# Layer 0's expert weights loaded in two parts, and the order of work in layer 1's last batches

## The chip, the cores and the metric

The kernel runs on one core of a Trainium2 chip. The metric is the device time of one execution in microseconds (us). The core has TensorE (matrix products, with its weight loads shown apart as PEld), VectorE (DVE), ScalarE (ACT), GpSimd (POOL) and SyncE (SP), which here only issues DMAs.

## What is computed

Two transformer layers over 8 sequences of 256 tokens of 128 features. Layer 0 is gated linear attention with 16 heads, then a mixture of a shared and 16 routed experts, of which each token uses 8. Layer 1 is linear attention with softmaxes over 8 heads, then a sparse mixture of 8 experts of width 512, of which each token uses 2. Both parts of both layers stand behind a normalisation with a scale and shift from a condition vector, and are added with a gate.

```python
# layer 0, experts: x is (8, 256, 128), 16 routed experts of width 128
gates = jnp.einsum('bsd,ed->bse', x, gate_w)
scores = jax.nn.sigmoid(gates)
_, inds = jax.lax.top_k(scores + expert_bias, 8)
h = jax.nn.silu(hg) * hu            # hg, hu: products with w_gate, w_up
ye = jnp.einsum('bsei,edi->bsed', h, w_down)
y = jnp.einsum('bsed,bse->bsd', ye, combine) + shared
# layer 1, attention, per head
q = jax.nn.softmax(q, axis=-2) * SCALE
k = jax.nn.softmax(k, axis=-1)
context = jnp.einsum('bhdn,bhen->bhde', k, v)
out = jnp.einsum('bhde,bhdn->bhen', context, q) @ Wo + bo
# layer 1, sparse experts
top_vals, top_idx = jax.lax.top_k(flat_x @ W_router + b_router, 2)
final_output += (relu(flat_x @ W1[e] + b1[e]) @ W2[e] + b2[e]) * w[:, None]
```

## The kernel before

The kernel is written engine by engine: each engine has its own program, in order, and the programs meet in semaphores. There is no planner; the order of the work is the order of the lines. Products of float32 precision are split into rounded high and low parts (names ending in H and L), three products for one.

**Layer 0's experts** (about 310 to 485 us). The tokens are four groups g of 512. Expert x uses place u = x % 2 of FW, FWH and FWL. FW holds its gate, up and down weights; `high` (ScalarE, L937) rounds gate and up into FWH, `low` (GpSimd, L701) writes the rest into FWL. Per group TensorE makes the gate and up products (`expert_products`), ScalarE writes SIL (`gate_step`, L1042), VectorE multiplies SIL with the up product into HB (`hidden`, L1456), TensorE makes the down product of the group before (`expert_down`, which reads FW's down part), and VectorE adds it to ACC (L1431 for the first expert, L1444 for later ones). Experts 0 and 1 come in the order of `FIRST`, in which the last batch of layer 0's attention ends: its normalisation (`modulate`, L999), its routing (`router_exp`, L1007; `batch_route`, `batch_choose`, L1354 to L1376) stand between the groups. From expert 2 on a loop runs over pairs of experts. SP reloads a place with `reload` (L600 to L604), which waits for `low` of the old expert and for its last down product, and is issued only after x_done and two loads for layer 1 (L606 to L608):

```python
def reload(x, u):
    sp.wait_ge(s_fw_lo, x + 1)
    sp.wait_ge(filled[5], use(x, NG - 1) + (base2[5] + 1))
    sp.dma_start(FW[:, u, :, :], ...).then_inc(s_fw[u], 16)
```

ScalarE runs `high(2, 0)` after n == 5 of `FIRST`, and after n == 7 it rounds layer 1's weights into WLH (L1063); GpSimd then writes WLL (L790) ahead of `low(2, 0)`.

**Layer 1's attention** (about 500 to 637 us). The batches b = 0 to 7 are software-pipelined: while batch b ends (`tail`), the projections of batch b + 1 (`proj`) and the normalisation and routing of batch b - 1 (`norm`) run. Batch 7 has no projections. In a batch VectorE works on the query and key softmaxes (L1502 to L1568), XH, the normalised rows (`batch_normed`, L1338), MS (L1579), QS (L1511), the reduction of slots (`reduce_slots`, L1516 to L1530), the residual (L1593 to L1600) and the routing (`take_route`, L1535 to L1550). GpSimd computes, in this order, BRS, the reciprocal deviations of batch b - 1 (`batch_deviations`, L737 and L738), the running counts of batch b - 2 (`running`), QN for batch b + 1 (L860), then for batch c = b - 2 the slots SLOT, where each token's row goes for its two experts (`make_slots`, L515 and L516), and the two routing weights in XD (L843 to L845, from EX, which ScalarE writes at L1082), and at last four scatters (`send`, L833; two choices times two tiles of 128 tokens) that put the rows into expert_rows in device memory:

```python
if key >= 2:
    slots(b - 2)
    pool.wait_ge(emptied[copied[b - 2][0]], copied[b - 2][1])
    send(b - 2, (0, 1))
```

For batch 7 VectorE already makes weights and slots (L1613 to L1622). TensorE fills gaps with `keep_busy`: products of IDN with WLR into a bank that nobody reads, 512 columns wide, four ahead of batch 7's `ctx`, one each ahead of `m` and `y`, then 4, 1, 1 and 9 after the batches. SP waits for all scatters (L653) before it loads the first rows (L644) of the **sparse experts**, 39 blocks of 128 rows (about 640 to 711 us).

## Time and profile before

| what | us |
|---|---|
| median of 3 runs (lowest to highest) | 734.76 (734.65 to 735.14) |
| the profiled execution | 736.03 |
| its span, first to last instruction | 734.0 |
| TensorE busy in it | 672.6 (92%) |
| VectorE, ScalarE, GpSimd busy | 475.4, 359.3, 257.9 |
| mean granted TensorE clock, of full speed | 0.971 |

The profile is of one execution, whose own time stands in the table beside its span. A busy TensorE is not TensorE at its peak: products are pipelined, and a product at the lower clock counts as busy for longer. The timeline gives start and length of each instruction, in us from the span's start; in brackets stands how long its engine was idle before it and whose event ended that. Merged lines (x8) give the time from the first to the end of the last. PEclk is the granted clock as a share of full speed.

### The profile page before, as it was taken

What the parts mean: (1) busy time and instruction counts of PE and PEld (TensorE: products, weight loads), DVE (VectorE), ACT (ScalarE), POOL (GpSimd) and SP (SyncE); (2) the same over time, 40 slices, a digit from 0 to 9 for tenths busy, and PEclk for the clock granted to TensorE, in tenths of its full rate; (3) what the DMA queues carried; (4) which work ended last, traced back from release to release, by engine and by line L of the source; (5) the groups of instructions that cost most, each with busy time, mean ns of one, the idle gap of its engine ahead of it and who ended that gap; (6) DMA issues with size and microseconds to landing.
All of it is one profiled execution on the core that took longest, in us unless ns stands there. A gap on an engine that the chain in (4) does not pass through costs nothing.

```text
span 734.0 us, 15022 instructions
## 1 busy us (share of the span) xinstructions
PE 672.6 (92%) x4773; PEld 559.4 (76%) x4773; DVE 475.4 (65%) x1385; ACT 359.3 (49%) x882; POOL 257.9 (35%) x391
## 2 busy tenths in 40 slices
PE   5789999999999999996999999997999988999990
PEld 4667877777777777775888888865898875599990
DVE  6545455656556565674777777786787873357764
ACT  3666575746574757442222222226666561066550
POOL 4222333434243324242000000054147666546660
PEclk9999999999999999996999999999999999799995
DMA  9155434334343434110000000004122300212225
GB/s 323 40 183 143 108 91 106 106 92 105 90 104 90 104 91 125 35 58 11 22 21 21 21 21 21 21 1 133 47 95 74 129 15 30 55 52 74 70 58 179
DMA packets 44746, 58.10 MB, mean 79 GB/s; under 512 B 3464, under 2 KB 38568, under 8 KB 42392
## 3 DMA queue, kind: packets, MB, share of 16 engines
q1 hardware_dynamic: 42424, 52.78, 25.4%
q0 software_dynamic: 2272, 4.69, 1.9%
q8 instruction: 27, 0.44, 0.2%
q14 instruction: 23, 0.19, 0.1%
HBM read 37.79 MB, written 15.47 MB: 73 GB/s over the span
## 4 chain that ended last, share of the span: by engine, by line
PE 63%; DVE 11%; ACT 8%; issue 8%; POOL 6%; DMA 3%; ACTq 0%; DVEq 0%; SPq 0%; POOLq 0%
PE bank L1704 61%; POOL expert_rows L833 4%; ACT DB L972 3%; ACT Q L943 1%; ACT SQ L985 1%; DVE XH L1179 1%; DVE PB L1287 1%; DMA OT<-wmod 1%; DMA HTB<-HT 1%; DVE TMP L1312 1%; PE bank L1872 1%; PE bank L2129 1%; ACT KT L1075 1%; POOL BRS L738 1%; DVE ST L1166 1%
## 5 line engine op out<-in xcount | busy, mean ns | idle before, releaser
L1287 DVE TENSOR_TENSOR PB<-bank,DB 128x512 f32<-128x512 f32 x96 | 61.9, 686 | 75.3 <-PE bank L1704 71.7
L1704 PE MATMUL bank<-HTB,WAH 128*128 128x256 f32 x512 | 103.0, 297 | 5.4 <-ACT Q L943 3.9
L1704 PEld LDWEIGHTS bank<-HTB,WAH 128*128 128x128 f32 x512 | 79.0, 189 | 22.5 <-ACT Q L943 7.8
L1704 PE MATMUL bank<-HT,FWH 128*128 128x512 f32 x272 | 92.7, 422 | 3.4 <-POOL FWL L701 3.4
L972 ACT ACTIVATE DB<-NR,NC 128x256 f32<-128x256 f32 (+1 forms) x256 | 93.4, 446 | 0.2 <-DVE PB L1287 0.2
L1042 ACT ACTIVATE SIL<-bank 128x512 f32<-128x512 f32 x68 | 40.4, 598 | 106.3 <-PE bank L1704 106.3
L1704 PEld LDWEIGHTS bank<-FW,HB 128*128 128x128 f32 x544 | 73.2, 197 | 11.5 <-DVE HB L1456 5.2
L1444 DVE SCALAR_TENSOR_TENSOR ACC<-bank,COMB,ACC 128x128 f32<-128x128 f32 x256 | 72.1, 345 | 14.4 <-PE bank L1704 10.9
L1704 PE MATMUL bank<-FW,HB 128*128 128x128 f32 x544 | 74.4, 281 | 4.3 <-DVE HB L1456 2.7
L1704 PE MATMUL bank<-HTB,WAL 128*128 128x256 f32 x256 | 72.1, 282 | 0.0
L1456 DVE TENSOR_TENSOR HB<-SIL,bank 128x512 f32<-128x512 f32 x68 | 46.7, 687 | 28.8 <-ACT SIL L1042 17.7
L701 POOL TENSOR_TENSOR FWL<-FW,FWH 128x256 fp32r<-128x256 f32 x17 | 12.4, 734 | 139.0 <-ACT FWH L937 139.0
L893 POOL DMA_INDIRECT result_rows<-YB,XB x39 | 43.2, 1108 | 37.7 <-DVE YB L1665 37.1
L1704 PE MATMUL bank<-Q,KG 64*128 64x128 f32 (+1 forms) x512 | 54.6, 343 | 0.7 <-ACT TO L943 0.7
L1704 PEld LDWEIGHTS bank<-HT,FWH 128*128 128x128 f32 x272 | 47.2, 194 | 10.4 <-issue 3.7
L1704 PE MATMUL bank<-HT,FWL 128*128 128x512 f32 x136 | 55.0, 404 | 0.0
L943 ACT ACTIVATE TO<-bank 128x512 f32<-128x512 f32 x32 | 19.1, 598 | 70.2 <-PE bank L1704 70.2
L1704 PE MATMUL bank<-PB,V 128*64 128x128 f32 (+1 forms) x512 | 52.2, 335 | 0.0
L722 POOL TENSOR_TENSOR HS<-SQ 128x512 f32<-128x512 f32 x16 | 20.6, 1291 | 88.1 <-ACT SQ L985 88.0
L1704 PEld LDWEIGHTS bank<-Q,KG 64*128 64x128 f32 x512 | 37.7, 186 | 16.6 <-issue 15.2
L1704 PEld LDWEIGHTS bank<-HTB,WAL 128*128 128x128 f32 x256 | 48.4, 189 | 0.0
L1154 ACT ACTIVATE HF<-bank,WS 128x128 f32<-128x128 f32 x124 | 35.4, 369 | 23.5 <-PE bank L1704 23.5
(239 smaller groups left out, 1411.4 us busy)
## 6 DMA issues: line engine op xcount, KB each, us to landing
NR<-decay_scratch SPq DMA_DIRECT2D x16, 1024.0 KB, 6.1
expert_rows<-FILL SPq DMA_DIRECT2D x16, 585.0 KB, 8.7
WALL<-w_ffn SPq DMA_DIRECT2D x8, 514.0 KB, 3.7
HTB<-HT SPq DMA_DIRECT2D x16, 256.0 KB, 2.5
FW<-w_ffn SPq DMA_DIRECT2D x17, 192.0 KB, 2.4
XB<-expert_rows SPq DMA_DIRECT2D x39, 65.0 KB, 1.9
GB<-gate_scratch SPq DMA_DIRECT2D x2, 1024.0 KB, 5.0
YK<-result_rows SPq DMA_DIRECT2D x4, 512.0 KB, 5.1
```

What stands on the lines that cost most here:

```text
L701: nc.gpsimd.tensor_tensor(FWL[:, u, :], FW[:, u, 0:2, :].rearrange("p k n -> p (k n)"), FWH[:, u, :].bitcast(F32), ALU.subtract).then_inc( ...
L722: nc.gpsimd.tensor_tensor(HS[:, hh, :], SQ[:, 0, :], SQ[:, 1, :], ALU.add).then_inc(s_hsum, 1)
L833: nc.gpsimd.indirect_dma_start(expert_rows[:, :], bass.IndirectOffsetOnAxis(ap=SLOT[:, c, k, t:t + 1], axis=0), XD[:, c, k, t, :].bitcast( ...
L893: nc.gpsimd.indirect_dma_start(result_rows[:, :], bass.IndirectOffsetOnAxis(ap=XB[:, k, t, D + 1:D + 2].bitcast(U32), axis=0), YB[:, k, t, ...
L943: nc.scalar.activation(out_, bank[k][:, :], func, scale=scale).then_inc(emptied[k], 1)
L972: a = nc.scalar.activation(DB[:, par, e, wide * x_:wide * x_ + wide], NR[:, hh, h, at:S], ACT.Exp, scale=-1.0, bias=NC[:, c, bass.ds(b, 1) ...
L1042: nc.scalar.activation(SIL[:, k, :], bank[k][:, :], ACT.Silu).then_inc(emptied[k], 1)
L1154: a = nc.scalar.activation(HF[:, j % n, f, :], bank[k][:, BLOCK * h:BLOCK * h + BLOCK], ACT.Relu, bias=weights_of(j)[:, 2 * FT * P + f:2 * ...
L1287: nc.vector.tensor_tensor(PB[:, par, e, :], bank[first + e][:, :], DB[:, par, e, :], ALU.mult).then_inc(emptied[first + e], 1)
L1444: a = nc.vector.scalar_tensor_tensor(v, bank[k][:, D * t:D * t + D], COMB[:, GT * g + t, bass.ds(x, 1)], v, ALU.mult, ALU.add)
L1456: nc.vector.tensor_tensor(HB[:, k, :], SIL[:, k, :], bank[2 + k][:, :], ALU.mult).then_inc(emptied[2 + k], 1)
L1704: return nc.tensor.matmul(out_, lhsT, rhs, start=start, stop=stop, **kw)
```

## The change

Loads: FW is loaded in two DMAs with a semaphore each, the gate and up parts (`reload_up`, counted in s_fw) and the down part (`reload_down`, counted in s_fwd). `reload_up` waits only for `low` of the old expert, and the first two are issued ahead of the wait for x_done; `reload_down` waits for the old expert's last down product. TensorE waits for s_fwd before the second group of each expert.

Order at the start of layer 0's experts: `modulate` stands after the fourth SIL instead of the third, `high(2, 0)` after the seventh instead of the sixth, and `low(2, 0)` and `low(3, 1)` ahead of WLL.

Layer 1's batches: GpSimd's weights (`weigh_slots`) stand ahead of QN and the slots behind it. For batches 5, 6 and 7 VectorE makes slots and weights. GpSimd issues half of batch 4's scatters in batch 6, and after the batches the rest with the deviations of batches 6 and 7 between them. The unread products ahead of `ctx`, `m` and `y` of batch 7 are 2, 2 and 1 of 256 columns; after the batches they are 6, 0 and 1 of 256, and the last 9 are as before.

```diff
         s_fw = [sem(f"s_fw{k}") for k in range(2)]
+        s_fwd = [sem(f"s_fwd{k}") for k in range(2)]
...
-        def make_slots(eng, chain, c):
...
-            par = c % 2
-            chain(eng, eng.tensor_tensor(SLF[:, par, 1, :], SLA[:, par, :], SLF[:, par, 0, :], ALU.subtract))
-            chain(eng, eng.tensor_copy(SLOT[:, c, :, :], SLF[:, par, :, :]))
...
             for k in range(2):
-                sp.dma_start(FW[:, k, :, :], w_ffn0[k]).then_inc(s_fw[k], 16)
+                sp.dma_start(FW[:, k, 0:2, :], w_ffn0[k][:, 0:2, :]).then_inc(s_fw[k], 16)
+                sp.dma_start(FW[:, k, 2, :], w_ffn0[k][:, 2, :]).then_inc(s_fwd[k], 16)
...
-            def reload(x, u):
+            def reload_up(x, u):
...
                 sp.wait_ge(s_fw_lo, x + 1)
+                sp.dma_start(FW[:, u, 0:2, :], w_ffn0[bass.ds(x + 2, 1)][:, :, 0:2, :].rearrange("o p k n -> p (o k) n")).then_inc(s_fw[u], 16)
...
+            def reload_down(x, u):
...
                 sp.wait_ge(filled[5], use(x, NG - 1) + (base2[5] + 1))
-                sp.dma_start(FW[:, u, :, :], w_ffn0[bass.ds(x + 2, 1)].rearrange("o p k n -> p (o k) n")).then_inc(s_fw[u], 16)
...
+                sp.dma_start(FW[:, u, 2, :], w_ffn0[bass.ds(x + 2, 1)][:, :, 2, :].rearrange("o p n -> p (o n)")).then_inc(s_fwd[u], 16)
...
+            reload_up(0, 0)
+            reload_up(1, 1)
...
             sp.dma_start(WO1[:, :, :], wo1).then_inc(s_wl_raw, 16)
-            reload(0, 0)
-            with sp.Fori(0, E0 // 2 - 1) as i:
-                reload(2 * i + 1, 1)
-                reload(2 * i + 2, 0)
+            reload_down(0, 0)
+            reload_down(1, 1)
+            reload_up(2, 0)
+            reload_down(2, 0)
+            with sp.Fori(0, E0 // 2 - 2) as i:
+                reload_up(2 * i + 3, 1)
+                reload_down(2 * i + 3, 1)
+                reload_up(2 * i + 4, 0)
+                reload_down(2 * i + 4, 0)
...
             nc.gpsimd.tensor_tensor(RUN[:, 0, :], START[:, :], IDN[:, 0:1].to_broadcast([P, E1]), ALU.mult).then_inc(s_const, 1)
+            low(2, 0)
+            low(3, 1)
...
             nc.gpsimd.tensor_tensor(WLL[:, :, :], WLR[:, :, :], WLH[:, :, :].bitcast(F32), ALU.subtract).then_inc(s_wl_lo, 1)
-            with pool.Fori(1, E0 // 2) as i:
+            with pool.Fori(2, E0 // 2) as i:
...
-            def slots(c):
...
-                pool.wait_ge(s_red, c + 1)
-                make_slots(nc.gpsimd, link_pool, c)
+            def weigh_slots(c):
...
+                if c:
+                    pool.wait_ge(s_slots, c + 1)
...
                 link_pool(pool, nc.gpsimd.tensor_tensor(weight_of(c, 0), DEN[:, :], MONE[:, :], ALU.pow))
-                nc.gpsimd.tensor_tensor(weight_of(c, 1), EX[:, par, :], weight_of(c, 0), ALU.mult).then_inc(s_slots, 1)
+                link_pool(pool, nc.gpsimd.tensor_tensor(weight_of(c, 1), EX[:, par, :], weight_of(c, 0), ALU.mult))
...
+            def slots(c):
...
+                pool.wait_ge(s_red, c + 1)
+                par = c % 2
+                link_pool(pool, nc.gpsimd.tensor_tensor(SLF[:, par, 1, :], SLA[:, par, :], SLF[:, par, 0, :], ALU.subtract))
+                nc.gpsimd.tensor_copy(SLOT[:, c, :, :], SLF[:, par, :, :]).then_inc(s_slots, 1)
...
                 if norm:
+                    copied[b - 1] = (U.bank((key, "ht")), U.done((key, "ht"), i))
+                if norm and proj:
                     batch_deviations(3, b - 1, 1 - u)
-                    copied[b - 1] = (U.bank((key, "ht")), U.done((key, "ht"), i))
-                if key >= 2:
+                if key >= 2 and proj:
                     running(b - 2)
+                    weigh_slots(b - 2)
...
                                                 ALU.mult).then_inc(s_qn, 1)
-                if key >= 2:
+                if key >= 2 and proj:
...
                     pool.wait_ge(emptied[copied[b - 2][0]], copied[b - 2][1])
-                    send(b - 2, (0, 1))
+                    send(b - 2, (0,) if b == 6 else (0, 1))
...
             batch(7, U_p3[7], 0, 7, 1, True, False, True)
+            batch_deviations(3, 6, 0)
+            running(5)
+            send(4, (1,))
+            pool.wait_ge(emptied[copied[5][0]], copied[5][1])
+            send(5, (0,))
             batch_deviations(3, 7, 1)
+            send(5, (1,))
             running(6)
-            slots(6)
...
                     mean_squares(16, U_p1[16], 0, 1)
-                if n == 2:
+                if n == 3:
...
                     router_exp(16, U_p1[16], 0, 1)
-                if n == 5:
+                if n == 6:
...
+            def make_slots(c, par):
...
+                dve.wait_ge(s_red, c + 1)
+                dve.wait_ge(s_slots, c + 1)
+                link(dve, nc.vector.tensor_tensor(SLF[:, par, 1, :], SLA[:, par, :], SLF[:, par, 0, :], ALU.subtract))
+                nc.vector.tensor_copy(SLOT[:, c, :, :], SLF[:, par, :, :]).then_inc(s_slots, 1)
...
+            def make_weights(c, par):
...
+                dve.wait_ge(s_ex, c + 1)
+                link(dve, nc.vector.tensor_scalar(DEN7[:, :], EX[:, par, :], 1.0, None, ALU.add))
+                link(dve, nc.vector.reciprocal(weight_of(c, 0), DEN7[:, :]))
+                nc.vector.tensor_tensor(weight_of(c, 1), EX[:, par, :], weight_of(c, 0), ALU.mult)
...
                                                 ALU.mult).then_inc(s_kmax, 1)
+                if key == 7:
+                    make_weights(5, 1)
...
                     reduce_slots(key, U, i, b - 2, u)
+                    make_slots(5, 1)
...
             batch_normed(3, 7, 1)
+            make_weights(6, 0)
             reduce_slots(8, U_p3[8], 0, 6, 0)
+            make_slots(6, 0)
             take_route(8, U_p3[8], 0, 7, 1)
-            dve.wait_ge(s_ex, 8)
-            link(dve, nc.vector.tensor_scalar(DEN7[:, :], EX[:, 1, :], 1.0, None, ALU.add))
-            link(dve, nc.vector.reciprocal(weight_of(7, 0), DEN7[:, :]))
-            nc.vector.tensor_tensor(weight_of(7, 1), EX[:, 1, :], weight_of(7, 0), ALU.mult)
+            make_weights(7, 1)
...
             reduce_slots(9, U_p3[8], 0, 7, 1)
-            dve.wait_ge(s_red, 8)
-            dve.wait_ge(s_slots, 8)
-            link(dve, nc.vector.tensor_tensor(SLF[:, 1, 1, :], SLA[:, 1, :], SLF[:, 1, 0, :], ALU.subtract))
-            nc.vector.tensor_copy(SLOT[:, 7, :, :], SLF[:, 1, :, :]).then_inc(s_slots, 1)
+            make_slots(7, 1)
...
-            def expert(x, u):
+            def expert(x, u, loads):
...
                     expert_products(x, u, g)
+                    if g == 1:
+                        pe.wait_ge(s_fwd[u], loads)
...
             pe.wait_ge(s_fw_lo, 2)
+            pe.wait_ge(s_fwd[0], 16)
+            pe.wait_ge(s_fwd[1], 16)
...
             with pe.Fori(0, E0 // 2 - 1) as i:
-                expert(2 * i + 2, 0)
-                expert(2 * i + 3, 1)
-            expert(E0, 0)
+                expert(2 * i + 2, 0, 16 * i + 32)
+                expert(2 * i + 3, 1, 16 * i + 32)
+            expert(E0, 0, 16 * (E0 // 2 + 1))
...
                     if not proj:
-                        keep_busy(U_p3[8], 3, 4)
+                        keep_busy(U_p3[8], 3, 2, WLR[:, 0, 0:S])
...
                     if not proj:
-                        keep_busy(U_p3[8], 3, 1)
+                        keep_busy(U_p3[8], 3, 2, WLR[:, 0, 0:S])
...
                     if not proj:
-                        keep_busy(U_p3[8], 3, 1)
+                        keep_busy(U_p3[8], 3, 1, WLR[:, 0, 0:S])
...
-            keep_busy(U_f, 5, 4)
+            keep_busy(U_f, 5, 6, WLR[:, 0, 0:S])
...
             rank(8, U_p3[8], 0, 6, 0)
-            keep_busy(U_f, 5, 1)
             route1(8, U_p3[8], 0, 7, 1)
-            keep_busy(U_f, 5, 1)
+            keep_busy(U_f, 5, 1, WLR[:, 0, 0:S])
```

## Rows read from the trace of the kernel before

**Rows 1.** The waits of TensorE over the run: us in total, times, longest us.
```profile
PE bank L1872 <- DVE XH L1338: 5.9, 5, 3.3
...
PE bank L1704 <- POOL FWL L701: 3.4, 1, 3.4
```

**Rows 2.** The timeline from 324 us: start, us, engine, line, operation, tiles, [idle before <- releaser].
```profile
324.87 0.56 ACT L999 ACTIVATE H<-bank,MODT 128x256 f32<-128x256 f32 x1 [3.67 <-PE bank L1872]
...
327.85 1.13 PE L1704 MATMUL bank<-FW,HB 128*128 128x128 f32 x8 [1.62 <-DVE ACC L1431]
...
334.37 0.34 DVE L1359 RECIPROCAL SCORE<-LEFT 128x32 f32<-128x32 f32 x1
...
336.77 0.19 DVE L1376 TENSOR_TENSOR COMB<-LEFT,TOTAL 128x32 f32<-128x32 f32 x1
338.03 0.42 ACT L937 ACTIVATE FWH<-FW 128x256 fp32r<-128x256 f32 x1 [6.56 <-DMA FW<-w_ffn]
...
339.71 2.07 PE L1704 MATMUL bank<-FW,HB 128*128 128x128 f32 x8 [2.71 <-DVE HB L1456]
...
340.87 3.42 POOL L790 TENSOR_TENSOR WLL<-WLR,WLH 128x1536 fp32r<-128x1536 f32 x1 [15.04 <-ACT WLH L1063]
...
345.23 1.22 PE L1704 MATMUL bank<-HT,FWH 128*128 128x512 f32 x2 [3.44 <-POOL FWL L701]
```

**Rows 3.** Stretches after the first stall: length, busy of PE, PEld, DVE, ACT, POOL, PEclk, DMA.
```profile
329.00:330.00 1.00, 1.00 (x6) 0.82 (x7) 1.00 (x5) 0.61 (x2) 0.00 (x0) 0.72 0.00 0
330.00:335.00 5.00, 5.00 (x24) 4.33 (x23) 2.64 (x11) 1.47 (x2) 0.00 (x0) 0.71 0.00 0
```

**Rows 4.** The timeline of two further groups of expert 2: first weight load of each.
```profile
351.96 0.30 PEld L1704 LDWEIGHTS bank<-HT,FWH 128*128 128x128 f32 x2
...
354.26 0.30 PEld L1704 LDWEIGHTS bank<-HT,FWH 128*128 128x128 f32 x2
```

**Rows 5.** Stretches between the same product of successive batches, layer 1's attention.
```profile
541.66:553.97 12.31, 12.16 (x94) 11.22 (x94) 10.56 (x41) 8.21 (x23) 7.19 (x11) 1.00 0.25 82
567.57:581.08 13.51, 12.59 (x94) 11.23 (x94) 10.63 (x40) 7.93 (x22) 9.04 (x16) 1.00 0.51 171
```

**Rows 6.** Groups of instructions, 548.7 to 603.1: count, busy, mean ns, idle before, releaser.
```profile
L860 POOL TENSOR_TENSOR QN<-QE,QS 128x512 f32<-128x512 f32 x8 | 8.2, 1042 | 9.1 <-DVE QS L1512 9.1
...
L1338 DVE TENSOR_SCALAR XH<-X,BMV,BRS 128x128 f32 x8 | 2.4, 343 | 7.0 <-POOL BRS L738 7.0
```

**Rows 7.** The timeline of the last batches, from 603 us on.
```profile
603.75 3.70 PE L1704 MATMUL bank<-WLR,IDN 128*128 128x512 f32 x8 [1.17 <-ACT KT L1075]
604.16 1.11 POOL L833 DMA_INDIRECT expert_rows<-XD,SLOT  x1 [1.09 <-ACT KT L1075]
...
615.39 1.22 POOL L833 DMA_INDIRECT expert_rows<-XD,SLOT  x1 [0.79 <-POOL XD L845]
...
620.71 0.72 POOL L738 TENSOR_TENSOR BRS<-BRS,MHALF 128x2 f32<-128x2 f32 x1
...
622.12 0.44 PE L1872 MATMUL bank<-IDN,XH 128*128 128x128 f32 x2 [3.33 <-DVE XH L1338]
...
626.61 1.09 POOL L833 DMA_INDIRECT expert_rows<-XD,SLOT  x1 [0.79 <-POOL XD L845]
...
635.57 0.96 POOL L833 DMA_INDIRECT expert_rows<-XD,SLOT  x1 [0.30 <-issue]
```

**Rows 8.** The timeline of SP's queue, 299 to 310 us.
```profile
306.37 0.37 SPq L593 DMA_DIRECT2D expert_rows<-FILL  x1
```

**Rows 9.** The DMA issues by tile: count, KB each, median us to landing.
```profile
FW<-w_ffn SPq DMA_DIRECT2D x17, 192.0 KB, 2.4
```

**Rows 10.** The timeline of GpSimd between two slots and the scatters of a batch.
```profile
574.44 0.19 POOL L516 CAST SLOT<-SLF 128x4 uint32<-128x4 f32 x1
...
575.87 0.20 POOL L845 TENSOR_TENSOR XD<-EX,XD 128x2 f32<-128x2 f32 x1
```

**Rows 11.** The first 20 us of the sparse experts: stretch and its busy times.
```profile
640.00:660.00 20.00, 19.84 (x176) 19.55 (x176) 10.97 (x34) 12.21 (x44) 8.21 (x8) 1.00 0.25 64
```

## The prediction, made before the result was known

> **What bounds the kernel now.** I read the waits of TensorE first, because the page shows it busy for 92% of the span: what can be won is where it stands, runs at the lower clock, or is not what the end waits for. Its waits name two places that this change touches [rows 1]: one wait of 3.4 us for FWL, and five waits, together 5.9 us, for XH.
>
> The timeline at the start of layer 0's experts shows the first place [rows 2]. Three stalls follow one another. SIL of the fourth group stands on ScalarE behind modulate, which waits 3.67 us for TensorE's transposes; the products down of that group then start 1.62 us late. Next, the rounded copy FWH of expert 2 waits 6.56 us for its load, with two SIL behind it; the products stall 2.71 us. Then low(2) stands on GpSimd behind the 3.42 us subtraction WLL, and expert 2 starts 3.44 us late. Each stall also costs clock. After the first, the granted clock is at its lower level, 1.2 GHz of 2.4, for 0.56 us of one stretch and 2.9 us of the next: means 0.72 and 0.71, where 0.5 is the lower level [rows 3]. After the second, eight products take 2.07 us instead of 1.13 [rows 2]. From then on a group of experts takes 2.30 us [rows 4], and TensorE does not stand again in this stage.
>
> The second place is layer 1's attention, batch by batch. From product to the same product of the next batch the one batch without scatters behind it took 12.31 us, a later one 13.51 [rows 5]; the two others measured the same way took 13.60 and 13.51. The groups of that stretch say why [rows 6]: VectorE stands 7.0 us in four batches before XH, waiting for GpSimd's deviations, which are queued behind the four scatters of a batch; GpSimd itself stands 9.1 us before QN. So the work goes in a circle: scatters, deviations, XH, QS, QN, slots, weights, scatters. After the last batch the circle opens into a line: the sixteen scatters of batches 4 to 7 run from 604.16 to 635.57, with TensorE waiting 3.33 us for XH among them [rows 7], and the sparse experts start behind the last one.
>
> The sums are made against the profiled execution: 736.03 us, its span 734.0. The median shown is 734.76, so 1.27 comes off at the end.
>
> **Start of layer 0's experts.** Removed are 1.62 + 1.73 (half of 0.56 + 2.9 at the lower clock) + 2.71 + 0.94 (2.07 less 1.13) + 3.44. Expert 2's first two groups take 6.73 us from 345.23 to 351.96 and would take 4.59 at the later rhythm [rows 2, 4]: another 2.14. Together 12.58.
>
> What makes this possible: the gate and up parts now wait only until low(0) and low(1) are done, which was at the kernel's start, so their loads are issued behind the last fill at about 307 us [rows 8] and lie there 20 us before they are read. SP's queue has nothing urgent behind them. high(2) moves behind one more SIL and finds its data; low(2) and low(3) go ahead of WLL. WLL then waits for expert 2's third group, and layer 1 needs it only after this stage. modulate still runs when its transposes come; the SIL that moved ahead of it has its bank filled a microsecond earlier.
>
> What is late next is VectorE. batch_choose takes 2.59 us, from 334.37 to the end of 336.77's row [rows 2], and stands ahead of the HB that the down products of (1,2) read. TensorE would come to these at 333.6 (337.0 less 1.62 and 1.73). VectorE's queue comes forward by 1.6 to 3.35 us, so choose ends between 333.6 and 335.4, HB 0.7 later, and TensorE stands 0.7 to 2.5 us. I take 1.4, and since this resembles the stall of 1.62, also its 1.73 of clock: 3.1 back. Net **-9.5**; ends -7.5 (stall 2.5 and 2.6 of clock) and -11.9 (0.7, no clock lost).
>
> In the loop each expert adds one DMA on SP and one wait on TensorE, for the down part before its second group. That load is issued when the expert two before is finished, a whole expert (four groups, 9.2 us) before it is read; 192 KB lands in 2.4 us [rows 4, 9]. I cost it at nothing; if the cover were gone it is the rival below. A wait itself I also cost at nothing: the first group of an expert has two today and keeps the 2.30 us. The skill speaks against the split. The Trainium skill, DMA: Bandwidth & Descriptors, Rules for kernel authors, says to join small transfers, since at 64 KB and less one pays mostly overhead. No row here has this transfer alone; by that rule the second DMA costs about as much again, which the sum need not count while it is hidden.
>
> **Batches in the loop.** GpSimd's three weight instructions run today between SLOT's end at 574.63 and 576.07, so 1.44 us [rows 10]; they move ahead of QN, into the 2.27 us (9.1 / 4) in which GpSimd stands anyway. EX, which they read, is written at the batch's start. Scatters, deviations and XH come 1.44 us earlier, VectorE's idle 1.75 us (7.0 / 4) before XH shrinks by that, and the circle of 13.51 becomes 12.07. TensorE then bounds it at the 12.3 of [rows 5]. Four times 1.2 less some friction: **-4.6**. Ends: -2.6, TensorE's own waits for XH here (5.9 less 3.3) [rows 1], and -5.8 (4 x 1.44).
>
> **The last batches.** Times in this part are those of before, without the shifts above. The first scatter of batch 4 comes at about 602.4 instead of 604.16. Ahead of the values' products in batch 7 the unread products shrink from 3.70 us (four of 512 columns [rows 7]) to a quarter of that, so slots of batch 5 come from VectorE at about 610.5. GpSimd's line is then: 15 steps of 1.28 us between scatters ((635.57 - 626.61) / 7 [rows 7]), that is 19.2; two deviations of about 1.0 (0.72 for the power, the rest the sum before it), two counts of about 0.6, four restarts after computing at 0.5 over an ordinary gap (0.79 less 0.30), about 1.8 of waiting for slots and statistics: 7.0, less 0.2 of gaps counted twice. The last scatter starts at 602.4 + 19.2 + 6.8 = 628.4 instead of 635.57: **-7.2**. The rest of VectorE's new work, some five short instructions a batch, lies beside scatters. Ends: -5.2 (each of two waits 1 us longer) and -9.0 (no waits at all).
>
> **Back comes** clock at the start of the sparse experts. The nine long unread products ahead of it are unchanged but start some 10 us earlier and end before the rows arrive; TensorE then stands about 2.7 us. After the 2.71 us stall it went on at the lower clock, and the next groups lost 2.14 [rows 2, 4]. In this stage TensorE is busy 19.84 of 20 us [rows 11], so a loss is not hidden: **+1.7**, ends 0 and +3.5.
>
> The sum: -9.5 - 4.6 - 7.2 + 1.7 = -19.6, from 736.03 to 716.4, and **715.2** for the median. Own range 711 to 719.5.
>
> **Rivals.**
> - The clock falls already in batch 7, because the unread products are shorter there. For it: the lower clock came after a stall of only 1.62 us [rows 2, 3], and XH's wait of 3.33 led to slow products too. Against: the gaps I expect up to batch 7's last product are below 0.3 us. Price: about 7 us of small products at half speed, some of it beside scatters, +5: 720. Chance 0.15. By the Trainium skill, TensorE: Matmul & The Clock Gate, Part 1, the throttled state is the default and activity releases it, which makes shorter products a risk; the trace agrees, with a clock of 0.71 after the first stall.
> - Neither restart costs clock: +1.73 and +1.7 fall away, 711.8. The short stall of 1.4 may be too short. Chance 0.12.
> - The change does not do what it says for the reload: high(2) still waits, because something holds the new loads on SP until the old place. Then the 2.71 and 3.44 stay mostly: 721. SP's last issue before, at 306.37 [rows 8], speaks against it. Chance 0.05.
> - Slower: the down parts arrive late in the loop. TensorE would stand at each of fifteen experts for up to a load, 2.4 us [rows 9], 36 us in all: 751. It decides once the issue comes later than 2.4 us before the second group, where I count 9.2. Chance 0.04.
> - It all but cancels: 0.02.
>
> **How the numbers follow.** My forecast has 0.62. The range takes in the first three rivals and most of the ends: 709.5 to 723. A measurement of this kernel tells about 0.2%, 1.5 us, from no change. Faster by more than that is 0.94 (forecast and first three rivals), same 0.02, slower 0.04.
>
> **What would show it.** Right: FW's loads near 307 us, FWH without a wait for DMA, expert 2's first group about 9 us earlier, one stall of 1 to 2 us ahead of it with batch_choose as its cause; batches of 12.3 us with no wait for XH; the sixteen scatters in 26 us; a lower clock in the first microseconds of the sparse experts. Wrong: a wait for a DMA of FW in the loop, batches still above 13 us with a wait moved to another tile, or scatters that wait for SLOT from VectorE.

## The result, and the profile after

The kernel after takes 710.1 us, the median of 4 runs (709.8 to 711.2), against 734.7 before: a ratio of 0.9657, 95% interval 0.9639 to 0.9675. That is 24.6 us less, and 5.1 us below the 715.2 forecast. The profiled execution took 709.94 us, its span is 708.1; before it was 734.0. The direction was right; the size was short by a fifth, and the time lies just below the forecast's own range of 711 to 719.5.

The page of the kernel after: first line, row of TensorE, and the granted clock in 40 slices.

```profile
span 708.1 us, 15056 instructions
...
PE 656.4 (93%) x4773; PEld 552.0 (78%) x4773; DVE 475.4 (67%) x1395; ACT 358.9 (51%) x882; POOL 254.7 (36%) x381
...
PEclk9999999999999999999999999999999999999995
```

TensorE runs 4773 products as before, in 16.2 us less busy time (672.6 before). Of this, 7.0 us are in the unread products, many of which are narrower now (27.6 us instead of 34.6). Products at the lower clock count as busy for longer, so the other 9.2 us are a first sign that clock came back, and not waits alone. The waits of TensorE that belong to the change, as in [rows 1]:

```profile
PE bank L2168 <- issue: 1.8, 1, 1.8
PE bank L1740 <- DVE HB L1479: 1.5, 1, 1.5
PE bank L1908 <- DVE XH L1361: 0.8, 1, 0.8
```

The wait for FWL is gone, the waits for XH fell from 5.9 us to 0.8, and the wait for HB is 1.5 us instead of the 2.71 of [rows 2]. New are 1.8 us ahead of the sparse experts. The timeline of after at the start of layer 0's experts, against [rows 2]:

```profile
306.79 0.62 SPq L599 DMA_DIRECT2D FW<-w_ffn  x1
...
331.09 0.41 ACT L960 ACTIVATE FWH<-FW 128x256 fp32r<-128x256 f32 x1
...
331.57 0.73 POOL L708 TENSOR_TENSOR FWL<-FW,FWH 128x256 fp32r<-128x256 f32 x1 [5.76 <-ACT FWH L960]
...
334.17 0.19 DVE L1399 TENSOR_TENSOR COMB<-LEFT,TOTAL 128x32 f32<-128x32 f32 x1
334.28 0.69 DVE L1479 TENSOR_TENSOR HB<-SIL,bank 128x512 f32<-128x512 f32 x1
...
335.02 1.16 PE L1740 MATMUL bank<-FW,HB 128*128 128x128 f32 x8 [1.48 <-DVE HB L1479]
```

FW is loaded at 306.79, FWH waits for no DMA, and one stall is left, 1.48 us, behind the last instruction of batch_choose (COMB) and the HB queued after it. The products behind that stall take 1.16 us, full speed.

Layer 1's batches, from a product to the same product of the next batch (length, busy PE, PEld, DVE, ACT, POOL, PEclk, DMA share, GB/s), against [rows 5], and the scatters and unread products of the last ones, against [rows 7]:

```profile
528.64:540.96 12.32, 12.16 (x94) 11.22 (x95) 10.54 (x41) 8.21 (x23) 8.42 (x13) 1.00 0.29 92
...
553.28:565.93 12.65, 12.16 (x94) 11.22 (x94) 10.87 (x42) 8.08 (x23) 9.33 (x17) 1.00 0.53 183
```

```profile
584.59 1.12 POOL L842 DMA_INDIRECT expert_rows<-XD,SLOT  x1 [0.79 <-POOL SLOT L861]
...
593.63 0.96 POOL L842 DMA_INDIRECT expert_rows<-XD,SLOT  x1 [2.34 <-DVE SLOT L1560]
...
602.56 9.67 PE L1740 MATMUL bank<-WLR,IDN 128*128 128x512 f32 x18
...
609.90 0.95 POOL L842 DMA_INDIRECT expert_rows<-XD,SLOT  x1 [0.30 <-issue]
...
614.04 0.30 PE L2168 MATMUL bank<-IDN,XB 128*128 128x128 f32 x1 [1.81 <-issue]
```

Three of four batches now take TensorE's own 12.3 us, the fourth 12.65. The sixteen scatters take 25.3 us (584.59 to 609.90) instead of 31.4. Between matching points of the two traces the 25.9 us of span come from six places:

| place | forecast | measured |
|---|---|---|
| start of layer 0's experts, to expert 2's second group | -9.5 | -11.2 |
| rest of layer 0's experts | 0 | -0.2 |
| passage to layer 1, one clock fall of before missing | none | -1.6 |
| batches, to the unread products of batch 7 | -4.6 | -4.6 |
| from there to the last scatter | -7.2 | -8.1 |
| last scatter to the end | +1.7 | -0.2 |

Clock is in three of the rows. After its stall at 335 us the kernel after lost none. At 510 us the trace of before shows a fall to the lower clock; at the same products the trace of after shows none. The sparse experts started at full clock.

### The profile page after: what moved, and what is told of

Same layout as the page of the kernel before. It is cut to its first block, busy times and chain, and to the rows that moved or that the text cites. A ratio compares the mean times of both kernels' runs of the same rounds, so it can differ in the third digit from the quotient of the medians.

```text
span 708.1 us, 15056 instructions
## 1 busy us (share of the span) xinstructions
PE 656.4 (93%) x4773; PEld 552.0 (78%) x4773; DVE 475.4 (67%) x1395; ACT 358.9 (51%) x882; POOL 254.7 (36%) x381
## 4 chain that ended last, share of the span: by engine, by line
PE 69%; DVE 12%; ACT 9%; issue 5%; DMA 3%; POOL 2%; ACTq 0%; DVEq 0%; SPq 0%; POOLq 0%
PE bank L1740 66%; ACT DB L995 3%; ACT Q L966 1%; POOL expert_rows L842 1%; ACT SQ L1008 1%; DVE QM L1525 1%; DVE XH L1202 1%; DVE PB L1310 1%; PE bank L1908 1%; DMA OT<-wmod 1%; DMA HTB<-HT 1%; PE bank L2168 1%; DVE QE L1526 1%; DVE TMP L1335 1%; DVE ST L1189 1%
## 5 line engine op out<-in xcount | busy, mean ns | idle before, releaser
L1740 PE MATMUL bank<-HT,FWH 128*128 128x512 f32 x272 | 90.9, 415 | 0.0
L1740 PEld LDWEIGHTS bank<-FW,HB 128*128 128x128 f32 x544 | 70.9, 191 | 8.1 <-DVE HB L1479 1.9
L1740 PE MATMUL bank<-FW,HB 128*128 128x128 f32 x544 | 71.9, 275 | 1.5 <-DVE HB L1479 1.5
```

Source lines behind the costliest of these rows:

```text
L1740: return nc.tensor.matmul(out_, lhsT, rhs, start=start, stop=stop, **kw)
```

## Experiments

The first three runs decide between two theories. Theory A: the three parts add up as forecast, and the extra gain is clock, because a short stall need not bring the lower clock. Theory B: each short stall costs clock, as the forecast had it, and an edit gave more than its term. Each later run has its own A and B, told in what was expected of it. All differences to before are between medians of runs on one chip.

### The three parts alone

**e1_loads** is before with the loads and the order at the start of layer 0 (`reload_up`, `reload_down`, `s_fwd`, `modulate`, `high(2)`, `low(2)`, `low(3)`), **e2_weigh** is before with `weigh_slots` ahead of QN for batches 0 to 4, **e4_tail** is before with the edits of the last batches alone.

```diff
 # e2_weigh, against before
                     running(b - 2)
+                    if proj:
+                        weigh_slots(b - 2)
...
-                    slots(b - 2)
+                    (place_slots if proj else slots)(b - 2)
```

> The kernel before with the loads in two parts and the new order at the start of layer 0's experts, and nothing of layer 1. Theory A (the parts add up, and a stall of about 1.5 us need not bring the lower clock): 11.2 us less at the start, as between the two traces, and 1.5 us less at the passage to layer 1, where the trace of before has the lower clock from 510.3 to 513.5 us and the trace of after has none; 12.5 to 13 us in all, about 722 us. Theory B (the forecast's: the stall behind batch_choose costs clock whenever it comes, and what was missing from the forecast came from layer 1's edits): 9.5 us less, about 725.3 us, with a granted clock near 0.7 behind the stall.

> The kernel before with the weights of batches 0 to 4 ahead of QN on GpSimd, and nothing else. Theory A: the circle of scatters, deviations and XH falls below TensorE's own 12.3 us; four batches lose 1.2 us each, 4.6 us in all, about 730.2 us, and TensorE's waits for XH in the loop go from 2.6 us to under 1. Theory B (GpSimd's scatters bound it all the same, since the weights only move on the same queue): under 2 us, over 733 us, with the waits for XH still there.

> The kernel before with the edits of the last batches alone: deviations between the scatters, slots and weights of batches 5 and 6 on VectorE, shorter unread products. The loop's batches keep their weights behind the slots. Theory A (the line of sixteen scatters sets the end): the sixteen scatters take about 24 us instead of 31.8; 8 us less, about 726.7 us. Theory B (the line gains only where the loop's weights move too): 5.2 us or less, over 729.5 us. The sum of this run, the loads alone and the weights alone against the whole change (24.6 us between the medians) tells whether the parts are independent: 12.7 + 4.6 + 8 = 25.3.

Measured against 735.46: e1_loads 723.59, 11.9 less (ratio 0.9838, 0.9816 to 0.9861); e2_weigh 730.51, 4.95 less (0.994, 0.9917 to 0.9964); e4_tail 724.96, 10.5 less (0.9856, 0.9833 to 0.9878). Theory A each time: e1_loads has the stall of 1.48 us and no lower clock behind it; e2_weigh has lost every wait for XH but one of 3.3 us in the last batches; e4_tail's scatters take 23.3 us, from 602.45 to 625.79. (My "24 instead of 31.8" was counted from TensorE's unread products; from the first scatter before took 31.4.) The parts sum to 27.3 us, 1.7 to 2.7 more than the whole change gave in its two series; each of the three intervals is some 1.7 us wide to either side, so the medians show no dependence. Between the same points of the traces the parts are independent: the start of layer 0's experts gives 11.3 us in e1_loads and in after, the loop's batches 4.6 in e2_weigh and in after, the last batches 8.1 in e4_tail and in after. (e4_tail has no 2 us wait for SLOT of batch 5, but its first scatter of batch 4 comes 0.4 us behind the start of the unread products in batch 7, in after 1.6 us ahead of it; the last one comes 23.8 us behind that start in both.)

These runs held the finding that matters most. e2_weigh and e4_tail have layer 0 exactly as before, with the same stall at 328 us, and yet they reach the second group of expert 2 1.9 and 2.0 us ahead of the trace of before. Windows behind it (columns as above), e2_weigh first, then e4_tail:

```profile
328.00:330.00 2.00, 2.00 (x16) 1.86 (x16) 2.00 (x7) 0.78 (x3) 0.00 (x0) 1.00 0.00 0
330.00:332.00 2.00, 2.00 (x14) 1.79 (x13) 0.79 (x3) 1.46 (x2) 0.00 (x0) 1.00 0.00 0
```

```profile
328.00:330.00 2.00, 1.99 (x15) 1.91 (x16) 2.00 (x6) 0.78 (x3) 0.00 (x0) 1.00 0.03 8
330.00:332.00 2.00, 2.00 (x15) 1.77 (x14) 0.79 (x4) 1.62 (x2) 0.00 (x0) 1.00 0.00 0
```

Where the trace of before shows 0.72 and then 0.71 [rows 3], both show 1.00. So the 1.73 us that the forecast read as the price of a 1.62 us stall belonged to one execution and not to the code. The place at 510 us says the same. These are the products behind ScalarE's KE, first in before, then in after, with a stall equal to 0.01 us:

```profile
509.53 1.17 PE L2014 MATMUL bank<-IDN,KE 128*128 128x128 f32 x8 [1.94 <-ACT KE L1107]
510.36 0.78 PE L1704 MATMUL bank<-WLH,HTB 128*128 128x512 f32 x1
```

```profile
498.08 1.06 PE L2054 MATMUL bank<-IDN,KE 128*128 128x128 f32 x8 [1.95 <-ACT KE L1130]
498.90 0.48 PE L1740 MATMUL bank<-WLH,HTB 128*128 128x512 f32 x1
```

The next product takes 0.78 us at the lower clock and 0.48 at the upper.

### Taking the clock apart

**e6_modulate** puts one line of after back; **e5_wide** gives after the unread products of before; **e14_fill** is e5_wide with three more long ones ahead of the sparse experts.

```diff
 # e6_modulate
-                if n == 3:
+                if n == 2:
                     modulate(0, 16, U_p1[16], 0, 7, 1)
 # e5_wide, at ctx; m, y and those after the batches likewise
-                        keep_busy(U_p3[8], 3, 2, WLR[:, 0, 0:S])
+                        keep_busy(U_p3[8], 3, 4)
 # e14_fill, beyond e5_wide
-            keep_busy(U_f, 5, 9)
+            keep_busy(U_f, 5, 12)
```

> The kernel after with modulate back at its old place on ScalarE, behind the third SIL, so that the products down of the fourth group come late again (1.62 us in the trace of before). Theory A (whether a stall of 1.5 to 2 us brings the lower clock differs from one execution to the next: two kernels whose layer 0 is that of before had the same stall of 1.62 us at full clock): the stall is there, and the stall behind batch_choose shrinks by as much, because VectorE has gained that time; between no change and 1.6 us more against after, and nothing more. Theory B (the forecast's: such a stall costs clock each time): 1.7 us on top, over 3 us more than after, with a granted clock near 0.7 behind it.

> The kernel after with the unread products of the last batches at their old width (512 columns, and as many as before). Theory A (they stand on the line ahead of the slots of batches 5 and 6, since the scatters wait 2.3 us for the slots of batch 5 in the trace of after): 3 us more, about 713 us, most of it ahead of batch 5's scatters. Theory B (the forecast's rival: the short ones cost clock, as the granted clock is at its lower level from 602.8 to 606 in the trace of after): the long ones win that back, 1 us more or no change, with a granted clock of 1 there.

> The kernel after with the wide unread products of the last batches (as in the run e5_wide) and three more of the long ones ahead of the sparse experts: 2.7 us more of them at full speed, into the 3.41 us in which TensorE stood there in e5_wide. Theory A (the forecast's step: an idle TensorE starts the sparse experts at the lower clock): the idle time falls to 0.8 us, the sparse experts start at full clock, and the 3 to 3.6 us by which they lasted longer in e5_wide come back; about 713 us. Theory B (the sparse experts of e5_wide lasted longer for another reason, as the rows' arrival): no change against e5_wide, 716.4 us, or slower by what the added products delay.

e6_modulate: 712.05 (against before 0.9684, 0.9664 to 0.9704), some 2 us above after, between the two theories and with intervals that overlap. Its profile has the stall of 1.62 us, 0.63 left behind batch_choose, and this time the lower clock:

```profile
330.00:332.00 2.00, 2.00 (x7) 1.62 (x7) 0.16 (x2) 1.15 (x2) 0.00 (x0) 0.50 0.00 0
```

So one stall of 1.62 us brought the lower clock in before and e6_modulate and not in e2_weigh and e4_tail. Counting over the traces of all 14 kernels, stalls of 1.2 to 2.1 us with full clock before them (the first at layer 0's experts, but for e15_low's, which runs into a longer one; the one at KE; the one ahead of the sparse experts): 4 of 28 were followed by the lower clock. The count leaves out a stall of 1.5 us at 46 us, behind which all 14 kept the clock. Stalls of 2.7 us and more, without the one at the start of the run and, in before, e2_weigh and e4_tail, the second of two close together: 10 of 10. That is a count, and no reason why the four fell. That unchanged code loses more clock in one execution than in another, eleven executions of before on one chip show: those with a mean clock of 0.977 or 0.978 took 731.8 to 734.7 us, those with 0.970 to 0.974 took 735.3 to 737.7, and only one stands apart (737.1 at 0.979).

e5_wide: 716.42 (0.9742, 0.9719 to 0.9765), about 6 us above after, where theory A said 3. It has full clock in the last batch and at the long unread products, and is slower all the same. These products take 7.97 us instead of after's 9.67 and end before the rows arrive, TensorE stands 3.4 us, and the sparse experts start at half speed; its timeline, and its windows there:

```profile
605.47 7.97 PE L1740 MATMUL bank<-WLR,IDN 128*128 128x512 f32 x18
616.85 0.99 PE L2169 MATMUL bank<-IDN,XB 128*128 128x128 f32 x2 [3.41 <-issue]
```

```profile
618.00:620.00 2.00, 2.00 (x10) 2.00 (x11) 0.17 (x1) 0.04 (x1) 0.00 (x0) 0.50 0.55 123
620.00:622.00 2.00, 2.00 (x12) 2.00 (x10) 0.29 (x1) 1.28 (x5) 0.00 (x0) 0.50 0.00 0
```

From the first rows to the end it takes 97.65 us (714.5 - 616.85), after 94.06 (708.1 - 614.04): 3.6 us more, with a mean clock of 0.62 in the first 8 us of it. The other 2.8 (616.85 against 614.04) come with the wider products ahead of the slots of batch 5, whose scatter waits 4.92 us instead of 2.34.

e14_fill: 713.22 (0.9697, 0.9663 to 0.9731), 3.2 us under e5_wide, theory A. TensorE stands 0.59 us, the clock stays up, and from the first rows to the end it takes 94.2 us (711.7 - 617.47):

```profile
617.47 0.30 PE L2169 MATMUL bank<-IDN,XB 128*128 128x128 f32 x1 [0.59 <-issue]
```

```profile
619.00:621.00 2.00, 2.00 (x20) 2.00 (x19) 0.58 (x2) 1.49 (x6) 0.00 (x0) 1.00 0.43 102
```

So an idle TensorE ahead of the sparse experts does cost what the forecast feared. The price differs: e1_loads and e2_weigh stand there nearly as long as e5_wide,

```profile
626.99 0.30 PE L2148 MATMUL bank<-IDN,XB 128*128 128x128 f32 x1 [3.39 <-issue]
```

```profile
632.68 0.77 PE L2146 MATMUL bank<-IDN,XB 128*128 128x128 f32 x2 [2.98 <-issue]
```

and take 95.7 and 95.5 us from there to the end, 1.6 and 1.4 more than after, with a mean clock of 0.79 in the first 8 us.

The kernel after escapes the price because its clock falls earlier, at 602.7 us, and the eighteen unread products that start there take 9.67 us instead of 7.97, so TensorE then stands 1.81 us and no longer. This is no accident of one trace: all nine kernels with the narrower unread products (after, e4_tail, e6_modulate, e7_choose, e8_one, e12_rank, e13_best, e15_low, e16_again) lose clock around that place with no stall of over 0.8 us in the 10 us before; e5_wide and e14_fill, which differ from after in the unread products alone, do not. In the nine the eighteen products take 9.5 to 10.8 us, TensorE stands 0 to 1.8 us, and the sparse experts take 93.9 to 94.3 us. The windows of after, from the eighteen products to the sparse experts:

```profile
604.00:606.00 2.00, 2.00 (x3) 0.67 (x2) 1.86 (x5) 0.00 (x0) 1.50 (x2) 0.50 0.11 35
...
615.00:618.00 3.00, 3.00 (x29) 3.00 (x29) 0.87 (x3) 1.92 (x8) 0.00 (x0) 1.00 0.39 91
```

### Which edit at layer 0's start does the work

**e8_one** is after with the reload in one piece, behind its two old waits; ScalarE's and GpSimd's order stay new. **e15_low** is after with the old order on GpSimd alone. **e7_choose** is after with batch_choose behind the HB that waited for it, and cut in two around the next HB.

```diff
 # e8_one, on SP
             sp.wait_ge(x_done, B)
...
-            reload_down(0, 0)
-            reload_down(1, 1)
...
+            reload(0, 0)
 # e15_low, on GpSimd
-            low(2, 0)
-            low(3, 1)
             pool.wait_ge(s_wl_hi, 1)
...
-            with pool.Fori(2, E0 // 2) as i:
+            with pool.Fori(1, E0 // 2) as i:
 # e7_choose, on VectorE: (1,) ends with match_replace; hidden writes HB
-            batch_choose(7, 1)
             hidden(1, 2, 1)
             first_expert(3)
+            batch_choose(7, 1, (1,))
             hidden(1, 3, 1)
+            batch_choose(7, 1, (2,))
```

> The kernel after with the reload in one piece behind its two old waits; the order moves on ScalarE and GpSimd stay. Theory A (the 11.2 us of the start come from the early loads, and the moved low and high only follow them): FWH of expert 2 waits for its load again, TensorE stands for it about 3 us and for low(2) 1 to 2 us more, the lower clock falls behind it as in every trace with the 2.7 us stall so far; 6 to 9 us more than after, about 717 to 719 us. Theory B (the order alone gives most of it): under 3 us more.

> The kernel after with low(2) and low(3) behind WLL on GpSimd again, as before; the loads in two parts, high(2) and modulate as after. The run with the reload in one piece was as fast as after, so that the order moves alone seem to suffice. Theory A (the order of low ahead of WLL carries the start of expert 2): low(2) ends at about 341 us instead of 332.3, expert 2 starts 5 us later, and a stall of that length brings the lower clock; 5 to 9 us more than after. Theory B (early loads or early low do it, each alone): under 2 us more.

> The kernel after with batch_choose cut in two on VectorE, the second half behind the next HB. Theory A (the stall of 1.48 us at 335.0 us of the trace of after has batch_choose as its cause): the HB comes 1.2 to 1.3 us earlier, the stall shrinks to 0.2 to 0.3 us, and the time falls by 1.2 to 1.5 us against after. Theory B (something else is late right behind it, as the weighted sums that empty the banks): the stall stays or moves by one group, under 0.5 us.

e8_one: 711.3 (0.969, 0.9662 to 0.9717; single runs 709.8 to 714.0). Theory A fell. The profiled execution, one of the two fast ones, is as fast as after (span 707.8):

```profile
334.40 0.42 ACT L947 ACTIVATE FWH<-FW 128x256 fp32r<-128x256 f32 x1 [3.39 <-DMA FW<-w_ffn]
...
334.58 1.16 PE L1727 MATMUL bank<-FW,HB 128*128 128x128 f32 x8 [1.22 <-DVE HB L1466]
...
334.89 0.73 POOL L695 TENSOR_TENSOR FWL<-FW,FWH 128x256 fp32r<-128x256 f32 x1 [9.27 <-ACT FWH L947]
...
335.88 0.73 PE L1727 MATMUL bank<-HT,FWH 128*128 128x512 f32 x2
```

FWH waits 3.39 us for its load, and nobody feels it: the SIL that TensorE needs is ahead of it now, the stall behind batch_choose holds TensorE until 334.58 anyway, and FWL is written at 335.62, just ahead of the products at 335.88. The other two executions, 712.7 and 714.0, are slower than all ten of after (709.1 to 711.2). Neither was traced, so it stays open whether the late load costs something in them.

e15_low: 715.85 (0.9739, 0.9704 to 0.9774), 6.1 us above after run beside it. Theory A; WLL stands ahead of FWL again:

```profile
334.87 3.44 POOL L797 TENSOR_TENSOR WLL<-WLR,WLH 128x1536 fp32r<-128x1536 f32 x1 [9.12 <-ACT WLH L1084]
...
338.27 0.72 POOL L708 TENSOR_TENSOR FWL<-FW,FWH 128x256 fp32r<-128x256 f32 x1
```

```profile
339.25 1.22 PE L1738 MATMUL bank<-HT,FWH 128*128 128x512 f32 x2 [3.39 <-POOL FWL L708]
```

The stall of 3.39 us is there with early loads, and the lower clock with it (0.50 from 337 to 343 us). So the order of low ahead of WLL carries much of this part, and the split loads alone would not do. That high stands behind one more SIL had no run of its own.

e7_choose: 709.17 (0.9653, 0.9634 to 0.9672), its stall at 335 us gone. The HB that stood behind batch_choose until 334.28 comes at 331.34, and its products at 333.20 instead of 335.02, without a wait:

```profile
331.34 0.68 DVE L1481 TENSOR_TENSOR HB<-SIL,bank 128x512 f32<-128x512 f32 x1
...
333.20 1.05 PE L1743 MATMUL bank<-FW,HB 128*128 128x128 f32 x8
```

The cause of the stall is shown: the place of batch_choose, ahead of that HB. The span is 706.4, 1.7 below that of after, but the medians' intervals overlap, so the gain is not decided.

### The line of scatters

**e12_rank** moves the products that rank batch 5 ahead of the unread ones in batch 7 and those of batch 6 ahead of its next transposes, with VectorE's slots to match; **e13_best** adds e7_choose and takes the routing of batch 6 ahead of the statistics of batch 7; **e16_again** is after itself beside it.

```diff
 # e12_rank, TensorE; GpSimd then sends (5, (0, 1)) ahead of the deviations of 7
                     if not proj:
+                        rank(key, U, i, b - 2, u)
                         keep_busy(U_p3[8], 3, 2, WLR[:, 0, 0:S])
...
 # e13_best, VectorE, beyond e12_rank
+                    if key == 7:
+                        take_route(key, U, i, b - 1, v)
```

> The kernel after with the products that rank batch 5 ahead of the unread products in batch 7, those of batch 6 ahead of its next turn, VectorE's slots to match, and all four scatters of batch 5 in one go ahead of the deviations of batch 7. Theory A (the line of sixteen scatters sets the end, and its one large gap in the trace of after is the 2.34 us wait for SLOT of batch 5): the sixteen scatters take 21.5 us instead of 23.75 (first wait gone, the rest as it was) against a forecast of 26; 1.5 to 2.3 us less than after. Theory B (the gap only moves, to batch 7's statistics or batch 6's slots): under 0.7 us.

> The kernel after with batch_choose in two halves, the products that rank batches 5 and 6 earlier, all four scatters of batch 5 in one go, and on VectorE the routing of batch 6 ahead of the statistics of batch 7. The run with the ranks alone moved the gap of 2.3 us from the slots of batch 5 to those of batch 6, whose routing stood 1.8 us behind the sums of batch 7 in VectorE's queue. Theory A: with the routing first the first scatter of batch 6 comes 1.2 us earlier, and the halves of batch_choose give 1.3 us as in their own run; 2 to 2.5 us less than after. Theory B (the gap moves on again, to the deviations or the slots of batch 7): 1.3 us less than after, from batch_choose alone.

> The kernel after itself, unchanged, beside the other three on one chip: 24.6 us less than before, as in its first runs (ratio 0.9657). If granted clock differs from one execution to the next, its single runs spread by 1 to 4 us with the mean granted clock going the other way.

e12_rank: 710.01 (0.9661, 0.9642 to 0.968), theory B. The gap went from batch 5 to batch 6, and the last scatter starts 25.3 us behind the first, as in after. (The 23.75 of the expectation was counted from the unread products, too.)

```profile
584.37 1.12 POOL L842 DMA_INDIRECT expert_rows<-XD,SLOT  x1 [0.79 <-POOL SLOT L861]
...
600.65 1.03 POOL L842 DMA_INDIRECT expert_rows<-XD,SLOT  x1 [2.22 <-DVE SLOT L1559]
...
609.66 0.95 POOL L842 DMA_INDIRECT expert_rows<-XD,SLOT  x1 [0.30 <-issue]
```

e13_best: 708.95 (0.9655, 0.9622 to 0.9688), beside e16_again 709.70 (0.9652, 0.9625 to 0.9679): no difference that these runs can tell. Its scatters take 25.0 us (582.68 to 607.71), so the gap moved on once more, to GpSimd's wait of 1.64 us for the statistics of batch 7, as theory B said. Routing, statistics and slots of three batches share VectorE in this stretch, and in these two runs whichever came first, another was late. e16_again repeats the result, 25.6 us less than before on its chip. Its six runs lie between 709.07 and 711.23. The two fastest have the highest mean clocks (709.07 at 0.986, 709.32 at 0.985), as expected, but the other four, 709.67 to 711.23, all show 0.984, so the clock does not explain the whole spread.

## Why the prediction was right, and where it failed

**Start of layer 0's experts, forecast -9.5, measured -11.2.** The six removed terms, 12.58 us, hold against the traced execution of before: 11.2 and the remaining stall of 1.48 give 12.7. The new stall was named with its cause (batch_choose) and its size (1.4). The first step that failed is "since this resembles the stall of 1.62, also its 1.73 of clock". The clock stayed up behind that stall in all six traces that have it at 1.48 us (after, e1_loads, e5_wide, e12_rank, e14_fill, e16_again), and the 1.62 us stall itself brought it down in two of four. For the same reason the 1.73 among the removed terms was no gain of the edits: e2_weigh and e4_tail come 1.9 and 2.0 us sooner there with the old code.

By the Trainium skill, TensorE: Matmul & The Clock Gate, Part 1, the throttled state is the default and activity releases it. The stalls of 2.7 us and more agree (10 of 10 at the lower clock); which short ones do it, the traces here do not settle.

**What makes this possible.** The forecast gave the gain to the early loads first of all. The traces do not bear that out: e8_one has the old loads and the whole gain in its profile, since the stall behind batch_choose hides the late one, while e15_low has the early loads and loses 6.1 us with the old order of low. The rival in which the reload still waits (721) had the wrong price for the same reason: 711.3. Whether the loads matter once that stall is gone, as in e7_choose, was not tried.

**The loop.** The second DMA costs nothing there, as forecast: no trace shows TensorE waiting for a load of FW in it. On the page that spoke against the split (the Trainium skill, DMA: Bandwidth & Descriptors, Rules for kernel authors: join small transfers) the traces agree about the price of a transfer. Issue to landing, after first, then e8_one:

```profile
FW<-w_ffn SPq DMA_DIRECT2D x17, 128.0 KB, 2.1
FW<-w_ffn SPq DMA_DIRECT2D x17, 64.0 KB, 1.9
```

```profile
FW<-w_ffn SPq DMA_DIRECT2D x17, 192.0 KB, 2.3
```

The 64 KB part takes nearly as long as the 128 KB part; it is hidden behind a whole expert. (The page puts its figure at transfers under 64 KB, not at 64 and less as the forecast had it; this one has 64.0.)

**Batches, -4.6.** Right in size and place, both in the whole and alone (e2_weigh, 4.95 between medians, 4.6 between the same products of the traces).

**Last batches, forecast -7.2, measured -8.1.** Sixteen scatters in 25.3 us against 26.0. The waits for slots and statistics were sized at 1.8 us; one of 2.34 for SLOT is the largest. Scatters that wait for SLOT were among the forecast's signs of being wrong; they came, and the term held all the same.

**Back comes clock, forecast +1.7, measured -0.2.** This is the second failed step. The mechanism is real: e1_loads and e2_weigh pay 1.6 and 1.4 us for stalls of 3.39 and 2.98, near the forecast's 1.7, and e5_wide pays 3.6 for 3.41, near its upper end of 3.5. But the forecast took the unread products at full clock, ending early; in after they run in part at the lower one, and the stall is 1.81 us instead of 2.7. The rival that had the clock fall in batch 7 (720) was right about the fall and wrong about the price, because what runs at half speed there is mostly unread.

**Together.** Of the 6.3 us between the forecast's sum of 19.6 and the 25.9 of span, 5.2 are clock: 1.7 at layer 0's start, 1.6 at the passage to layer 1, which no edit touches, and 1.9 at the sparse experts; the rest is the last batches' 0.9 and 0.2 in the loop. In outcome the rival "neither restart costs clock" (711.8, chance 0.12) came true. One trace of before had been read as if each of its clock falls belonged to the code. Its time of 736.03 was 1.27 above the median; the forecast took that off at the end, and kept its clock falls in the terms.

## What to carry to other kernels

A clock fall behind a short stall, seen in one profiled execution, is a chance and not a price: look at the same instructions in a second trace before it enters a sum. Where TensorE must stand for longer, ahead of dependent products, unread products up to the end of the wait kept the clock here (e14_fill), and their length should be fitted to that wait at full clock. Before a stall is put down to a load, ask which other wait ends at the same time: it may hide the load, and a change of order alone may do.

## What the runs showed of the hardware that was not expected

The same code of layer 0 with the same stall of 1.6 us went on at 1.2 GHz in one execution (before) and at 2.4 GHz in two (e2_weigh, e4_tail). And a lower clock can pay: in after it stretched products that nobody reads from 7.97 to 9.67 us, and the idle time behind them ended at 1.81 us; with the same products at full clock, e5_wide stood 3.4 us and lost 3.6 in the next stage. That after would have lost something without the stretch is argued from e5_wide, e14_fill, e1_loads and e2_weigh, not shown. The price of such a stall was no constant: 1.6, 1.4 and 3.6 us for 3.39, 2.98 and 3.41. The narrower unread products brought a clock fall without any long stall in nine of nine traces; why is not settled. Why four of 28 short stalls brought the lower clock and 24 did not stays open.
